# Three stages of a 12-stage decoder: where a residual is added, how a norm is spread over steps, and when top-k's outputs are computed

## What was changed

wkv: TensorE first multiplies the tiles of x with the identity into the accumulator of the output product; ScalarE copies the sum to `r`; VectorE's addition is gone.

L1x: each norm step handles one batch of each of several stages of the two norms in every step (8 more steps at the end) rather than four at once; the last scaling is ScalarE's. The scaling of the output by the reciprocal stands before VectorE's wait for GpSimd's power, and TensorE's attended products are split in halves around the output projection.

Top-k: products with the diagonal and all that follows come one step later (`d = n - 2`), with one more buffer of V; the reciprocal stands after the second round of maxima; ScalarE's and TensorE's streams are reordered.

```diff
 # attention (L1x; two_norms) - GpSimd
-                    pool.tensor_tensor(norm_bufs[1][3][:], norm_bufs[1][2][:], core.neghalf[:, 0:GL], ALU.pow).then_inc(rstd, 1)
+                    i, u = n - 6, n - 10
+                    if has(i):
+                        pool.tensor_tensor(xb[:, i % GL, :], tile(X, i), bet[:], ALU.add).then_inc(xb_ready, 1)
+                    if has(i) and i % GL == 0:
+                        pool.tensor_tensor(nrs1[g % 2][:], nve1[:], core.neghalf[:, 0:GL], ALU.pow).then_inc(rstd1, 1)
+                    if has(u) and u % GL == 0:
+                        pool.tensor_tensor(nrs2[g % 2][:], nve2[:], core.neghalf[:, 0:GL], ALU.pow).then_inc(rstd, 1)
+                        pool.tensor_tensor(nm2[g % 2][:].unsqueeze(2), nmv2[g % 2][:, :, 0:1], nrs2[g % 2][:].unsqueeze(2), ALU.mult).then_inc(centre2, 1)
+                        pool.tensor_scalar(nm2[g % 2][:], nm2[g % 2][:], -1.0, None, ALU.mult).then_inc(shift2, 1)
 # TensorE
+                if form == "bounded" and tail:
+                    attended((True, False))
                 if output:
                     projected()
                 if form == "bounded" and tail:
-                    attended()
+                    attended((False, True))
 # ScalarE, after the exponentials and the copy of x's transpose
+                    u = n - 11
+                    if has(u):
+                        at(act, shift2, u // GL)
+                        act.activation(tile(X, u), tile(rm, u % RING), ACT.Identity, bias=nm2[...], scale=nrs2[...]).then_inc(finished, 1)
 # VectorE
+                if output and form == "bounded":
+                    output_scaled()
                 if front and form == "bounded":
                     at(dve, norm_ready, f)
...
-                        for b in range(GL):
-                            dve.scalar_tensor_tensor(out=rm[:, b, :], in0=tile(kept, g * GL + b), scalar=mv_[:, b, 0:1], in1=gam[:],
-                                                     op0=ALU.subtract, op1=ALU.mult).then_inc(scaled1, 1)
...
+                    e, i = n - 3, n - 7
+                    if has(e):
+                        dve.bn_stats(nst1[e % 2][:], tile(kept, e)).then_inc(stats1, 1)
+                    if has(i):
+                        dve.scalar_tensor_tensor(out=tile(rm, i % RING), in0=tile(kept, i), scalar=nmv1[...], in1=gam[:], ...)
+                    if has(e):
+                        dve.bn_aggr(nmv1[e // GL % 2][:, e % GL, :], nst1[e % 2][:]).then_inc(mean_var1, 1)
+                    if has(i):
+                        dve.scalar_tensor_tensor(out=tile(rm, i % RING), in0=tile(rm, i % RING), scalar=nrs1[...], in1=xb[:, i % GL, :], ...)
+                        dve.bn_stats(nst2[i % 2][:], tile(rm, i % RING)).then_inc(stats, 1)
...
 # wkv
+                pe.matmul(out_ps[:], core.ident[:], X[:, g * GR:(g + 1) * GR, :], start=True, stop=False, skip_group_check=True)
                 for b in range(GR):
-                    last = pe.matmul(out_ps[:, b, :], y[g % 2][:, b * T:(b + 1) * T], Wo[:], start=True, stop=True)
+                    last = pe.matmul(out_ps[:, b, :], y[g % 2][:, b * T:(b + 1) * T], Wo[:], start=False, stop=True, skip_group_check=True)
...
+            def summed(g):
+                at(act, S_.out_psum, g)
+                act.activation(r[g % 3][:], out_ps[:], ACT.Copy).then_inc(S_.sum_ready, 1)
...
                 if 0 <= i - 3 < GROUPS:
                     normed(i - 3)
+                if 0 <= i - 2 < GROUPS:
+                    summed(i - 2)
...
-                dve.tensor_tensor(r[g % 3][:], out_ps[:], X[:, g * GR:(g + 1) * GR, :], ALU.add).then_inc(S_.sum_ready, 1)
 # topk - TensorE: the order of a step is now
 #   products with diag (d), transpose of x (f), context (d), projections (f), film (d), turn (w), scores (f)
-                f, d, w = n + 1, n - 1, n - 3
+                f, d, w = n + 1, n - 2, n - 4
...
 # ScalarE: film (e), copy of attn (d), xT (f), copy of context (d), exp (n), q, k, V (f), turned Y (w), chosen exp (n)
-                f, d, e, w = n + 1, n - 1, n - 2, n - 3
+                f, d, e, w = n + 1, n - 2, n - 3, n - 4
...
 # VectorE
-                    if has(d):
-                        reciprocal()
                     for q in range(1, ROUNDS):
                         largest(q)
+                        if q == 1 and has(d):
+                            reciprocal()
                         take(q)
```

More of the change, by code:

```diff
@@ L308, in attention @@
     GL = 4
-    rm, xb = (s.sb("rm", [T, GL, D]), s.sb("xb", [T, GL, D])) if two_norms else (None, None)
+    RING = 8
+    if two_norms:
+        rm, xb = s.sb("rm", [T, RING, D]), s.sb("xb", [T, GL, D])
+        nst1, nst2 = s.lanes("nst1", [T, 6]), s.lanes("nst2", [T, 6])
+        nmv1, nmv2 = s.lanes("nmv1", [T, GL, 2]), s.lanes("nmv2", [T, GL, 2])
+        nve1, nve2 = s.sb("nve1", [T, GL]), s.sb("nve2", [T, GL])
+        nrs1, nrs2, nm2 = s.lanes("nrs1", [T, GL]), s.lanes("nrs2", [T, GL]), s.lanes("nm2", [T, GL])
     norm_bufs = [[s.sb(f"{tag}{k}", shape) for tag, shape in (("st", [T, GL, 6]), ("mv", [T, GL, 2]), ("ve", [T, GL]), ("rs", [T, GL]))]
@@ L343, in attention @@
     if two_norms:
-        stats1, mean_var1, var_eps1, rstd1, scaled1, xb_ready, r_ready = sems(
-            "stats1 mean_var1 var_eps1 rstd1 scaled1 xb_ready r_ready")
+        stats1, mean_var1, var_eps1, rstd1, centred, xb_ready, r_ready, centre2, shift2 = sems(
+            "stats1 mean_var1 var_eps1 rstd1 centred xb_ready r_ready centre2 shift2")
     if post == "gate":
@@ L366, in tile, with has @@
         return buffer[:, n, :]
+    def has(n):
+        return 0 <= n < nb
     def steps(eng, step):
@@ L381, in steps @@
         step(nb + 3, 1)
+        if two_norms:
+            for n in range(nb + 4, nb + 12):
+                step(n, n % 2)
     def group_after(d, later):
@@ L441, in step @@
                 g = group_after(d, 1)
[L442 to L447, removed]
-                    at(pool, var_eps, g)
-                    pool.tensor_tensor(norm_bufs[1][3][:], norm_bufs[1][2][:], core.neghalf[:, 0:GL], ALU.pow).then_inc(rstd, 1)
@@ L450, in step @@
[L450 to L461, removed]
+                if g is not None and not two_norms:
+                    at(pool, var_eps, g)
+                    pool.tensor_tensor(norm_bufs[0][3][:], norm_bufs[0][2][:], core.neghalf[:, 0:GL], ALU.pow).then_inc(rstd, 1)
@@ new lines, in step @@
+                if two_norms:
+                    i, u = n - 6, n - 10
+                    if has(i):
+                        if i >= GL:
+                            at(pool, r_ready, i - GL)
+                        pool.tensor_tensor(xb[:, i % GL, :], tile(X, i), bet[:], ALU.add).then_inc(xb_ready, 1)
+                    if has(i) and i % GL == 0:
+                        g = i // GL
+                        at(pool, var_eps1, g)
+                        pool.tensor_tensor(nrs1[g % 2][:], nve1[:], core.neghalf[:, 0:GL], ALU.pow).then_inc(rstd1, 1)
+                    if has(u) and u % GL == 0:
+                        g = u // GL
+                        at(pool, var_eps, g)
+                        if g >= 2:
+                            at(pool, finished, GL * (g - 2) + GL - 1)
+                        pool.tensor_tensor(nrs2[g % 2][:], nve2[:], core.neghalf[:, 0:GL], ALU.pow).then_inc(rstd, 1)
+                        at(pool, rstd, g)
+                        pool.tensor_tensor(nm2[g % 2][:].unsqueeze(2), nmv2[g % 2][:, :, 0:1], nrs2[g % 2][:].unsqueeze(2), ALU.mult).then_inc(centre2, 1)
+                        at(pool, centre2, g)
+                        pool.tensor_scalar(nm2[g % 2][:], nm2[g % 2][:], -1.0, None, ALU.mult).then_inc(shift2, 1)
@@ L580, in turn_qk, with attended @@
                     last.then_inc(qkT_psum, 1)
[L582 to L586, removed]
+                def attended(parts=(True, True)):
+                    if parts[0]:
+                        at(pe, pT_ready[0], t)
+                        at(pe, pT_ready[1], t)
+                        at(pe, v_ready, t)
                     if small:
-                        if t >= 1:
+                        if t >= 1 and parts[0]:
                             pe.wait_ge(o_ready, t)
-                        for c in range(C):
+                        for c in range(0 if parts[0] else C // 2, C if parts[1] else C // 2):
                             for j in range(J):
@@ L594, in attended @@
                                                  PTs[1 - p][:, j, c, :], start=True, stop=True)
-                        last.then_inc(outT_psum, 1)
+                        if parts[1]:
+                            last.then_inc(outT_psum, 1)
                     else:
@@ L692, in step @@
                     turned_x(n + 2)
+                if two_norms:
+                    u = n - 11
+                    if has(u):
+                        at(act, shift2, u // GL)
```

(133 more changed lines are left out.)

4 lines of the change are left out of this document (removed).

## What the kernel has to compute

```python
# layer 0, context block ("topk" in the kernel), first half
scores = einsum('bthd,bghd->bhtg', Q, K) / sqrt(32)          # 4 heads of 32
topv, topi = top_k(scores, 32)
attn = zeros_like(scores).at[bi, hi, ti, topi].set(softmax(topv))
c_t = einsum('btg,bgd->btd', attn.mean(axis=1), x_vision @ Wv)
x = layernorm(x_text, g_norm_in, b_norm_in)
scale_in, shift_in = split(c_t @ W_film_in + b_film_in, 2, axis=-1)
x = x * (1.0 + mod_gate * scale_in) + mod_gate * shift_in
scale_out, shift_out = split(c_t @ W_film_out + b_film_out, 2, axis=-1)
...
# layer 1, attention block ("wkv")
rwkv = sigmoid(r) * wkv(time_decay, time_first, k, v)
x = _layernorm(x + einsum('btd,cd->btc', rwkv, Wo))
# layer 1, context block ("L1x"): 16 heads of 8
Qp = query @ Wq + bq; K = _l2norm(key @ Wk + bk); V = value @ Wv + bv; Q = _l2norm(Qp)
out = softmax(einsum(Q, K) * SCALE) @ V
r = layernorm(out @ Wo + bo + Qp) * ln_gamma + ln_beta
x = _layernorm(x + r)
```

## Where the time went without the edit

| what | us |
|---|---|
| median of 3 runs | 2218.56 (2210.21 to 2253.33) |
| the profiled execution: its own time | 2214.62 |
| its span on the slowest core (core 1) | 2212.8 |
| spans of all cores | 2163.2 to 2212.8 |
| busy in the span: PE, DVE, ACT, POOL | 1544.6, 1279.5, 779.7, 763.7 |
| mean granted TensorE clock | 0.738 of full speed |

### Its profile

One profiled execution on the slowest core, in us unless ns is written; L12 is line 12 of the kernel. 1 busy time (PEld: TensorE's weight loads), 2 busy tenths in 40 slices (PEclk: granted clock), 3 DMA queues, 4 the chain that ended last, 5 costly groups with the idle time before them and its releaser, 6 DMA issues. The chain is left out here.

```text
span 2212.8 us, 36242 instructions; the slowest of 8 cores (2163.2 to 2212.8 us)
## 1 busy us (share of the span) xinstructions
PE 1544.6 (70%) x12476; PEld 1212.4 (55%) x12476; DVE 1279.5 (58%) x4569; ACT 779.7 (35%) x2165; POOL 763.7 (35%) x1068
## 2 busy tenths in 40 slices
PE   5989947777775764964448787764693764768668
PEld 4777735555553554942236666554592553556446
DVE  2577778777755645759944444546381945342332
ACT  2445534444443211632322333223460123323242
POOL 1799845555544423532321111111535010010300
PEclk9999965555567665986656767775795886877679
DMA  3000023210012035320020000009432002003000
GB/s 80 2 2 2 3 43 62 44 24 6 6 19 90 1 26 38 52 55 10 10 75 29 6 5 6 5 2 77 83 69 53 1 10 88 1 20 94 1 1 6
DMA packets 90390, 66.67 MB, mean 30 GB/s; under 512 B 28360, under 2 KB 84160, under 8 KB 89952
## 3 DMA queue, kind: packets, MB, share of 16 engines
q1 hardware_dynamic: 82160, 51.57, 13.2%
q0 software_dynamic: 5168, 11.91, 3.1%
q10 hardware_dynamic: 2880, 0.86, 0.2%
HBM read 52.49 MB, written 11.83 MB: 29 GB/s over the span
## 5 line engine op out<-in xcount | busy, mean ns | idle before, releaser
L440 POOL TENSOR_TENSOR L1x_ss<-L1x_ss,neghalf 128x2 f32<-128x2 f32 x32 | 22.6, 706 | 240.2 <-DVE L1x_ss L804 240.2
L3167 DVE MATCH_REPLACE8 topk_W<-topk_m,topk_W 128x120 f32<-128x120 f32 x384 | 98.3, 267 | 0.0
L1267 DVE TENSOR_REDUCE L0self_mpad<-L0self_bank 128x8 f32<-128x1024 f32 x64 | 75.3, 1219 | 29.1 <-PE L0self_bank L1096 29.1
L487 PE MATMUL L1x_bank<-L1x_q,L1x_k 32*120 32x128 f32 x1024 | 80.8, 304 | 0.3 <-ACT L1x_q L700 0.3
L1204 ACT ACTIVATE L0self_PT<-L0self_bank 128x1024 f32<-128x1024 f32 x64 | 65.5, 1024 | 41.6 <-PE L0self_bank L1111 41.6
L3161 DVE MAX8 topk_m<-topk_W 128x8 f32<-128x120 f32 x384 | 79.0, 267 | 0.0
L3007 POOL TENSOR_TENSOR topk_diag<-ident,topk_rz 128x512 f32<-128x512 f32 x32 | 33.2, 1039 | 124.1 <-DVE topk_rz L3172 124.1
L853 DVE COPY L1x_k<-L1x_bank 128x480 f32<-128x480 f32 x32 | 21.1, 658 | 95.0 <-PE L1x_bank L578 95.0
L1111 PE MATMUL L0self_bank<-L0self_mT,L0self_sel 32*128 32x128 f32 x1024 | 74.6, 284 | 0.8 <-DVE L0self_mT L1282 0.4
L3086 PE MATMUL topk_bank<-topk_wf,topk_cT 128*128 128x512 f32 x64 | 66.4, 1141 | 11.7 <-ACT topk_cT L3125 11.7
L487 PEld LDWEIGHTS L1x_bank<-L1x_q,L1x_k 32*120 32x120 f32 x1024 | 67.6, 199 | 11.8 <-issue 7.1
(11 more groups left out here) (848 smaller groups left out, 4926.4 us busy)
## 6 DMA issues: line engine op xcount, KB each, us to landing
toeplitz<-s4d_kernel SPq DMA_DIRECT2D x8, 1024.0 KB, 9.3
L2experts_table<-in_L_experts SPq DMA_DIRECT2D x8, 514.5 KB, 7.9
L3experts_table<-in_L_experts SPq DMA_DIRECT2D x8, 514.5 KB, 8.3
L0ffn_W<-in_L_experts_w SPq DMA_DIRECT2D x1, 4096.0 KB
L1ffn_W<-in_L_experts_w SPq DMA_DIRECT2D x1, 4096.0 KB
L0ffn_finished<-L0ffn_z SPq DMA_DIRECT2D x9, 256.0 KB
L1ffn_finished<-L1ffn_z SPq DMA_DIRECT2D x9, 256.0 KB
L0ffn_rows<-X SPq DMA_DIRECT2D x1, 2048.0 KB, 32.4
```

What stands on the lines that cost most here:

```text
L487: last = pe.matmul(scores[0:K, j, c * T:(c + 1) * T], k4[rows, c, :], q4[rows, c, :], start=True, stop=True)
L1267: dve.tensor_reduce(mpad[half][:, own, 0:4], scores[:, own, :].rearrange("t j (c k) -> t j c k", k=T), AX.X, ALU.max).then_inc(max_ready[h ...
L3167: dve.match_replace(W[:, h, :], m8[n % 2][:, q, h, :], W[:, h, :] if q else scores[:, h, :], TAKEN).then_inc(R.taken, 1)
```

## Measured

New time over old: 0.9346, so faster.

The median fell from 2220.31 us (2210.21 to 2253.33, 4 runs) to 2073.57 us (2071.37 to 2115.69, 4 runs). The ratio of after to before is 0.9346, with a 95% interval of 0.9285 to 0.9407.

What follows compares the result with a forecast made beforehand. VectorE was taken to pace top-k, and a loop through VectorE and TensorE layer 1's context attention. Gains of 50 + 26 + 2 = 78 us off 2218 gave 2140 us, range 2100 to 2185.

Steps and rivals of the forecast that it cites:

- the price of the early scaling: Layer 1's context attention: scaling the output ahead of the wait for GpSimd's power saves 32 x 0.82 = 26 us.
- Spreading the norms: Layer 1's context attention: counted as nothing, since a little norm work in every step delays every step and the drain lengthens.
- Top-k, 50 us forecast: Top-k: VectorE's idle time before the reciprocal, 64 us over 32 steps, goes; 50 counted because TensorE's chain lies close behind.
- wkv, 2 us forecast: wkv: 8 additions leave VectorE, 5.5 us; the last sum queuing on ScalarE costs an estimated 3 us; 2 us remain.
- the rival: TensorE's top-k chain about 10 us a step, norm pieces undoing the second gain: 2220 us; chance within 2% 0.13.

## Review

### Why the prediction was wrong

The direction was right, and the gain was 147 us where 78 were forecast. The main cause of the measured outcome is two changes of order: in the context attention of layer 1 VectorE scales the output before it waits for GpSimd's power (56.8 us when done alone, of the stage's 81.0), and in top-k the products behind the reciprocal run one step later in reordered streams (66.7 us).

- **The step that failed: the price of the early scaling, 26 us.** It was taken as VectorE's wait for the power alone, 0.82 us in each of 32 steps, with TensorE's work as fixed. Done alone of this stage's changes, the scaling took the stage from 360.8 to 304.0 us, 56.8. In the stretch from the first to the last step TensorE's idle time fell by 22.9 us (66.7 to 43.8, means of the cores), near the forecast; the other 32.4 us are TensorE's rows, the same products in 227.1 us instead of 259.5, while the granted clock of the stage rose from 0.736 to 0.824. This part the forecast had put at nothing. That the clock has a price of its own was shown apart: with products that nobody reads put into TensorE's waits of the old kernel, and no wait between engines changed, the clock went to 0.815 and the stage lost 16.5 us. The bracket of 0.82 us was not the whole distance either. Behind the wait and ahead of the scaling stood also a product on VectorE; from VectorE's last small operation to TensorE's start the distance was 1.95 to 2.22 us in most steps before and 0.71 in most after, 40 to 48 us in 32 steps. TensorE's own waits for the scaled output lost less, from 36.9 us in all to 5.6, as in most fourth steps it came late itself and had waited only some 0.3 us; and its wait for VectorE's additions ahead of the turn of x rose by 4.3. What the shorter waits would give at an unchanged clock was not measured.
- **Spreading the norms, counted as nothing.** Alone it was worth nothing, 360.7 us against 360.8: TensorE waited 9.6 us less for the additions behind VectorE's lumps of norms and 10.5 us more for the scaled output. With the early scaling and the attended products in halves in place it took 293.5 down to 279.9 us on the same four cores, and the clock from 0.82 to 0.865. So the term had no value of its own, but 14 us behind the other; the sum of single terms could not show that.
- **Top-k, 50 us forecast, 66.7 measured.** The forecast took 64 us of idle time off VectorE and held 14 of them back for TensorE's chain. The wait was 62.6 us in all and went wholly; the 14 us were not needed, since after the shift a step takes 7.92 us, VectorE's work alone. One reading in this step was wrong, so that the near size is in part luck: that VectorE set the pace and the reciprocal's place mattered. Moved alone in the old kernel, behind 0.83 us more of VectorE's work, the reciprocal was waited for 13.9 us less, and the stage still took 311.2 of 312.1 us; put back in the new one it left it at 245.4. The pace was a loop of TensorE and ScalarE of some 10 us, in which VectorE's wait was slack. Which of the shift and the new order broke this loop, and what part of it was the low clock (0.56 before, 0.73 after), stays open. The Trainium skill, page "Perfetto Trace Analysis", section "Optimization Strategy", advises to find the gaps on the engine in question and to make what blocks it start sooner or end faster. The runs agree: the change after which ScalarE's sums were there ahead of VectorE gave 66.7 us, the waiter moved later 0.9.
- **wkv, 2 us forecast, none measured** (145.3 before, 146.9 after): the additions' 5.5 us came back as 6.2 us in which VectorE waits for ScalarE's sum. The forecast held back 3 us for the last sum, an estimate with no row behind it; the wait for that sum was 3.97 us, and three earlier ones make the rest.
- **The range of 2100 to 2185** had no room for a clock that rises with a denser TensorE. Nor did the rival, that TensorE's top-k chain holds at 10 us a step, come true.

### What to carry to other kernels

When a move takes a wait out of a stage in which TensorE is busy four fifths of the time at a low granted clock, do not take TensorE's work as fixed: here the waits gave 22.9 us and the same products at a higher clock 32.4. Read what stands between the wait and the engine that hangs on it, too, and not the wait's bracket alone. Ahead of treating an idle time as the gain, follow the other engines once round the loop: if a round of theirs is as long as the step, the idle time is slack, and only what shortens that round helps. A term that is worth nothing alone can be worth something behind another: the spread norms gave nothing alone and 14 us behind the early scaling.

### What the runs showed of the hardware

Work added to TensorE made a stage faster: with one product of 128 x 384 that nobody reads in each step, put where TensorE waits, and two more in every fourth step, the context attention took 344.3 us where it had taken 360.8, at a granted clock of 0.815 against 0.736. In the old kernel three successive steps, each from one first addition to the next, read so (columns: stretch, length, busy time and count on PE, PEld, DVE, ACT, POOL, then the clock):

```profile
1289.85:1303.38 13.53, 9.97 (x100) 7.97 (x100) 7.23 (x30) 3.47 (x6) 2.14 (x3) 0.74 0.04 9
1303.38:1314.15 10.77, 9.06 (x70) 7.19 (x72) 4.67 (x17) 3.47 (x6) 2.11 (x3) 0.53 0.00 0
1314.15:1323.57 9.42, 7.41 (x82) 6.10 (x83) 3.97 (x13) 3.37 (x6) 1.13 (x2) 0.82 0.03 7
```

TensorE's rows at the start of the second of these steps, and in the third:

```profile
1304.41 0.45 PE L542 MATMUL L1x_bank<-ident,X 128*128 128x128 f32 x1 [2.83 <-DVE L1x_U L797]
1304.78 2.06 PE L487 MATMUL L1x_bank<-L1x_q,L1x_k 32*120 32x128 f32 x16
...
1315.40 1.14 PE L487 MATMUL L1x_bank<-L1x_q,L1x_k 32*120 32x128 f32 x16
```

The first step ends with VectorE's lump of norms; TensorE then stands idle 2.83 us, and the next step runs almost wholly at the lower level of 1.2 GHz (0.53), its first score products taking 2.06 us against 1.14 at 2.4 GHz. The Trainium skill, page "TensorE: Matmul & The Clock Gate", section "Part 1: The HAM clock gate", says that the throttled clock is the default and that activity releases it; the fillers' run agrees, 0.736 to 0.815.
